# Cross attentions with three units in flight, one accumulator bank, one preparation bank, and normalization on query rows

### What does this kernel compute?

```python
# layer 0 (masked): weights of the softmax are multiplied by a side input, and there is an output projection
q = split_heads(ln(x) @ wq + bq); k = split_heads(ctx @ wk + bk); v = split_heads(ctx @ wv + bv)
attn = softmax(q @ k.T / sqrt(dh) + neg(mask)) * group_prob
x = x + merge_heads(attn @ v) @ wo + bo
...
# layer 1 (not masked): plain softmax, no output projection
x = x + merge_heads(softmax(q @ k.T / sqrt(dh)) @ v)
```

### What was edited?

Scores get banks 0 to 5, so that TensorE issues the scores of unit u+3 before the sums of unit u. Sums and denominators share bank 6: the matrix of ones becomes `den_ones`, nine columns of which the last is one, so that the masked denominator lands in the ninth row of each head's block. All preparation steps of the next batch go through bank 7, at fixed units of the batch (`AT_...`), each waiting for the one before it to be read. The context rows and side inputs are loaded into two buffers in turn. In the unmasked layer VectorE takes over the copies of the transposed context. The sums are transposed to query rows, and the reciprocal is taken of the 16 denominators of a row (128x16); `wo_rows`, `spread_den` and the identity's copy in DRAM go away, and the masked layer transposes the result once more for its output projection.

```diff
-        wo_rows = sb("wo_rows", [P, RT, D])
-        ctx_rows = sb("ctx_rows", [P, CPG, D])
+        ctx_rows = sb("ctx_rows", [P, 2, CPG, D])
...
-        gp = sb("gp", [P, GK])
+        wo, attT = sb("wo", [P, D]), sb("attT", [P, BT])
+        gp = sb("gp", [P, 2, GK])
...
+        AHEAD = 3
+        AT_KEYS, AT_VALUES, AT_SIDES, AT_ROWS = (1, 8, 19, 26), (3, 10, 21, 28), (5, 12, 23, 30), (6, 17, 24, 31)
+        AT_LIVE, AT_QUERIES, AT_OUTPUTS, AT_SPREAD = 9, 13, 15, 16
...
 # TensorE
+        def score(u):
...
+            if u >= AHEAD:
+                pe.wait_ge(exp_out, n - AHEAD + 1)
...
-                    bank[2 * hf + t][:, rr * 2 * P:(rr + 1) * 2 * P],
+                    bank[2 * (u % AHEAD) + half][:, rr * 2 * P:(rr + 1) * 2 * P],
...
-                    bank[5][32 * j:32 * j + 32, 2 * hf * P:(2 * hf + 2) * P], ones32[:],
+                    bank[6][32 * j:32 * j + DH + 1, 2 * hf * P:(2 * hf + 2) * P], den_ones[:],
...
-                    last = nc.tensor.matmul(bank[4][32 * j:32 * j + VW, r * P:(r + 1) * P],
+                    last = nc.tensor.matmul(bank[6][32 * j:32 * j + VW, r * P:(r + 1) * P],
...
+        def values_step(b, g):
+            n = G0 + b * GPB + g
+            if b:
+                pe.wait_ge(k2_out, n + 1)
...
+        def sides_step(b, g):
...
+                if b:
+                    pe.wait_ge(v_out, m + 1)
...
+        def outputs(b):
+            pe.wait_ge(acc_out, B0 + b + 1)
...
+            for r in range(RT):
+                last = nc.tensor.transpose(bank[7][:, r * P:(r + 1) * P], num[:, b, r * P:(r + 1) * P], ident[:])
+            last.then_inc(num_turned, 1)
...
+        for b in range(B):
+            for t in range(NU):
+                if b * NU + t + AHEAD < B * NU:
+                    score(b * NU + t + AHEAD)
...
+                mix(b * NU + t)
+                if b + 1 < B:
+                    if t in AT_KEYS:
+                        keys_step(b + 1, AT_KEYS.index(t))
+                    if t in AT_VALUES:
+                        values_step(b + 1, AT_VALUES.index(t))
...
 # VectorE
+        def outputs(b):
+            dve.wait_ge(num_turned, B0 + b + 1)
+            by_head = bank[7].rearrange("p (h s) -> p h s", h=H)
+            nc.vector.reciprocal(rden[:], by_head[:, :, DH]).then_inc(den_inverted, 1)
+            dve.wait_ge(den_inverted, B0 + b + 1)
+            nc.vector.tensor_tensor(att_rows[:, b, :].rearrange("p (h d) -> p h d", h=H),
+                                    by_head[:, :, 0:DH], bcast(rden[:], 2, DH), ALU.mult).then_inc(attended, 1)
...
 # after the last unit
-        nc.vector.reciprocal(den[:, b, :], bank[5 if masked else 0][:]).then_inc(attended_steps, 1)
...
+        nc.vector.reciprocal(rden[:], by_head[:, :, DH]).then_inc(den_inverted, 1)
```

More of the change, by code:

```diff
@@ L594, in load @@
                         sp.dma_start(dst, src).then_inc(w_in, 16)
-                    sp.dma_start(ctx_rows[:], rows_dram[0]).then_inc(ctx_in, 16)
+                    for m in range(2):
+                        sp.dma_start(ctx_rows[:, m, :, :], rows_dram[m]).then_inc(ctx_in[m], 16)
                     if masked:
@@ L670, in _ @@
                     @block.gpsimd
                     def _(pool):
[L672 to L675, removed]
+                        if not masked:
                             nc.gpsimd.memset(v[:, :, :, :, DH:VW], 1.0).then_inc(rings_ready, 1)
-                    AFTER = (2, 5, 7)
-                    def is_last(g):
-                        return isinstance(g, int) and g == GPB - 1
@@ L683, in rows_bank @@
[L683 to L687, removed]
                     @block.tensor
                     def _(pe):
-                        pe.wait_ge(rings_ready, 2 * layer + 2)
-                        if layer == 0:
-                            pe.sem_inc(mixed_out, MIXED_AHEAD)
                         def turn(m):
-                            if not isinstance(m, int) or m >= GPB:
+                            b, g = divmod(m - 1, GPB)
@@ L734, in values_step @@
                                 for c in range(CPG):
-                                    last = nc.tensor.transpose(bank[6][:, c * P:(c + 1) * P],
-                                                               gp[:, c * P:(c + 1) * P], ident[:])
+                                    last = nc.tensor.transpose(keys_bank(b)[:, c * P:(c + 1) * P],
+                                                               gp[:, m % 2, c * P:(c + 1) * P], ident[:])
                                 last.then_inc(sides_turned, 1)
-                        def rows_step(b, g):
-                            if not (b + 1 == B and is_last(g)):
-                                turn(b * GPB + g + 1)
@@ L751, in queries @@
                             last.then_inc(q_turned, 1)
-                        def score(b, n, c, hf):
-                            pe.wait_ge(exp_out, n - 1 + EXP_AHEAD)
+                        def outputs(b):
+                            pe.wait_ge(acc_out, B0 + b + 1)
+                            if b + 2 < B:
+                                pe.wait_ge(q_parts_out, 2 * (B0 + b + 3))
+                            elif masked:
+                                pe.wait_ge(gpT_out, NGL)
+                            else:
+                                pe.wait_ge(v_out, G0 + NGL)
+                            for r in range(RT):
+                                last = nc.tensor.transpose(bank[7][:, r * P:(r + 1) * P], num[:, b, r * P:(r + 1) * P],
+                                                           ident[:])
+                            last.then_inc(num_turned, 1)
@@ L756, in score @@
                             for rr in range(2):
-                                for t in range(2):
-                                    rows = slice(64 * t, 64 * t + 64)
+                                for half in range(2):
+                                    rows = slice(64 * half, 64 * half + 64)
                                     last = nc.tensor.matmul(
-                                        bank[2 * hf + t][:, rr * 2 * P:(rr + 1) * 2 * P],
+                                        bank[2 * (u % AHEAD) + half][:, rr * 2 * P:(rr + 1) * 2 * P],
@@ new lines, in _ @@
+                            for t in range(NU):
+                                if masked and b and t == 0:
+                                    act.wait_ge(mixed_out, U0 + b * NU)
+                                    nc.scalar.activation(num[:, b - 1, :], bank[6][:], ACT.Copy).then_inc(acc_out, 1)
+                                if b * NU + t + AHEAD < B * NU:
+                                    exponentials(b * NU + t + AHEAD)
+                                if b + 1 < B:
+                                    if t in AT_KEYS:
+                                        keys_step(b + 1, AT_KEYS.index(t))
+                                    if t in AT_SIDES:
+                                        sides_step(b + 1, AT_SIDES.index(t))
+                                    if t == AT_QUERIES:
+                                        queries(b + 1)
+                                    if t == AT_SPREAD:
+                                        spread_queries(b + 1)
+                                    if masked and t in AT_ROWS and (b + 1) * GPB + AT_ROWS.index(t) + 1 < NGL:
+                                        rows_copy((b + 1) * GPB + AT_ROWS.index(t) + 1)
+                                if b + 1 == B and t == AT_BOUNDS:
+                                    act.wait_ge(checked, 3 * layer + 1)
+                                    nc.scalar.activation(q_abs[:], bank[7][:], ACT.Abs).then_inc(q_abs_out, 1)
@@ L1134, in _ @@
                         live_queries(0)
+                        if not masked:
+                            rows_copy(0)
                         for g in range(GPB):
                             keys_step(0, g)
+                            if g + 1 < GPB and not masked:
+                                rows_copy(g + 1)
                             values_step(0, g)
@@ L1142, in _ @@
                         if masked:
-                            first_weights(0, 0)
-                            first_weights(0, 1)
+                            for u in range(AHEAD):
+                                weigh(u)
+                        else:
+                            rows_copy(GPB)
                         for b in range(B):
-                            if b >= 1 and not masked:
-                                dve.wait_ge(mixed_out, last_mixed(b - 1))
-                                nc.vector.tensor_copy(num[:, b - 1, :], bank[4][:]).then_inc(acc_out, 1)
@@ L1160, in _ @@
-                            if b >= 1 and not masked:
-                                dve.wait_ge(den_spread, b)
-                                nc.vector.reciprocal(den[:, b - 1, :], bank[5][:]).then_inc(attended_steps, 1)
-                                dve.wait_ge(attended_steps, D0 + b)
```

(44 more changed lines are left out.)

489 lines of the change are left out of this document (231 added, 258 removed).

### What does the profiler show before the change?

The page is one execution under the profiler, slowest core; times in us unless marked ns, Lnnn a source line. Parts: engine busy times, 40 slices in busy tenths (PEclk is TensorE's granted clock), DMA queues, the critical chain, the costliest instruction groups (busy, mean ns, idle before and its releaser), DMA issues. The chain is left out here.

```text
span 790.0 us, 18445 instructions
## 1 busy us (share of the span) xinstructions
PE 629.4 (80%) x7825; PEld 378.2 (48%) x7825; DVE 382.5 (48%) x607; ACT 395.6 (50%) x495; POOL 14.3 (2%) x34
## 2 busy tenths in 40 slices
PE   2658898898998984489759995599999979534597
PEld 1424454454554543346758664345555544313365
DVE  2338597688889995123271444312232331434144
ACT  1336576675687860153213221388988878202221
POOL 2000000000000000000000001000000000010000
PEclk9779899998999998689959996889999998956699
DMA  3299369656236000952000002755656550001300
GB/s 78 83 162 239 84 108 225 150 82 101 63 68 109 3 2 2 228 199 96 1 2 1 1 0 61 134 82 107 109 109 108 96 81 3 1 18 62 99 1 14
DMA packets 54997, 62.62 MB, mean 79 GB/s; under 512 B 10280, under 2 KB 36864, under 8 KB 53888
## 3 DMA queue, kind: packets, MB, share of 16 engines
q1 hardware_dynamic: 54912, 61.40, 37.1%
HBM read 50.57 MB, written 10.81 MB: 78 GB/s over the span
## 5 line engine op out<-in xcount | busy, mean ns | idle before, releaser
L1048 DVE TENSOR_TENSOR xa_g_ring<-xa_e_ring,xa_gpT 128x1024 f32<-128x1024 f32 x128 | 153.2, 1217 | 46.9 <-ACT xa_e_ring L930 28.8
L930 ACT ACTIVATE xa_e_ring<-banks,xa_neg 128x1024 f32<-128x1024 f32 x128 | 142.0, 1114 | 28.1 <-PE banks L759 26.9
L930 ACT ACTIVATE xa_e_ring<-banks 128x1024 f32<-128x1024 f32 x128 | 122.1, 1033 | 15.2 <-PE banks L759 15.1
L759 PE MATMUL banks<-xa_q_blocks,xa_kstack 64*128 64x256 f16 x1024 | 103.4, 282 | 6.9 <-DMA xa_kstack<-k_scratch 3.0
L782 PE MATMUL banks<-xa_g_ring,xa_v 128*8 128x128 f32 x2048 | 82.6, 278 | 12.3 <-DVE xa_g_ring L1048 9.5
L774 PE MATMUL banks<-xa_e_ring,ones 128*32 128x256 f32 x1024 | 83.5, 398 | 2.0 <-ACT xa_e_ring L930 2.0
L782 PE MATMUL banks<-xa_e_ring,xa_v 128*9 128x128 f32 x2048 | 82.6, 281 | 0.0
L782 PEld LDWEIGHTS banks<-xa_g_ring,xa_v 128*8 128x8 f32 x2048 | 55.5, 91 | 43.5 <-DVE xa_g_ring L1048 18.2
L759 PEld LDWEIGHTS banks<-xa_q_blocks,xa_kstack 64*128 64x128 f16 x1024 | 29.8, 95 | 76.2 <-issue 50.9
L1019 DVE SCALAR_TENSOR_TENSOR xa_k<-banks,xa_bk,xa_k 128x512 f16<-128x512 f32 x32 | 24.0, 751 | 80.9 <-ACT xa_k L895 80.7
L782 PEld LDWEIGHTS banks<-xa_e_ring,xa_v 128*9 128x9 f32 x2048 | 43.9, 91 | 28.8 <-issue 27.9
(11 more groups left out here) (286 smaller groups left out, 771.0 us busy)
## 6 DMA issues: line engine op xcount, KB each, us to landing
xa_kstack<-k_scratch SPq DMA_DIRECT2D x128, 128.0 KB, 5.8
xa_ctx_rows<-in_ctx_dram SPq DMA_DIRECT2D x32, 256.0 KB, 4.1
k_scratch<-xa_k SPq DMA_DIRECT2D x32, 256.0 KB, 2.5
xa_gp<-in_fside_BxSxS_dram SPq DMA_DIRECT2D x16, 256.0 KB, 4.5
xa_mask_rows<-in_mask_BxSxS_ik_dram SPq DMA_DIRECT2D x4, 1024.0 KB
xa_next_rows<-in_mask_BxSxS_ik_dram SPq DMA_DIRECT2D x4, 896.0 KB
ret_lam_scratch<-ret_lam SPq DMA_DIRECT2D x4, 512.0 KB, 4.0
ret_lamw<-ret_lam_scratch SPq DMA_DIRECT2D x4, 512.0 KB, 5.1
```

Of the source, the lines that this page charges most:

```text
L759: last = nc.tensor.matmul(bank[2 * hf + t][:, rr * 2 * P:(rr + 1) * 2 * P], cols(kstack[rows, b % 2, 2 * hf + rr, :], c, P), q_blocks[rows ...
L930: nc.scalar.activation(e_ring[:, k, :, :].rearrange("p (r c) t -> p r (c t)", r=2), banks[:, 2 * (k % 2):2 * (k % 2) + 2, :], ACT.Exp, bia ...
L1048: nc.vector.tensor_tensor(g_ring[:, k, :, :], e_ring[:, k, :, :], bcast(weights, 1, 8), ALU.mult).then_inc(weighted_out, 1)
```

### What were the times without the change?

| | us |
|---|---|
| median of the runs | 791.57 |
| the profiled execution, its time | 791.7 |
| its span in the trace | 790.0 |
| TensorE matmuls busy | 629.4 (80%) |
| VectorE busy | 382.5 (48%) |
| ScalarE busy | 395.6 (50%) |
| masked layer, first scores issued to last product started | 52.1 to 298.0 |
| unmasked layer, first exponential started to last one started | 513.9 to 676.8 |
| mean of one exponential, masked and unmasked | 1.114 and 1.033 |
| mean of one product with the side input | 1.217 |

### What happened to the run time?

Change in run time: -5.5%.

The changed kernel takes 744.58 us (median of 4 runs, 743.97 to 746.12) against 788.12 us before (4 runs): a ratio of 0.9446 with a 95% interval of 0.9408 to 0.9483. The span of the profiled execution went from 790.0 to 742.3 us; the profiled execution before lies some 4 us above its median, so the two traces are 47.7 us apart where the medians are 43.5.

| us | before | after | difference |
|---|---|---|---|
| ahead of the first norm | 6.39 | 5.63 | -0.8 |
| masked cross attention, norm to norm | 308.9 | 276.4 | -32.5 |
| ... up to its first exponential | 46.4 | 41.0 | -5.4 |
| ... first to last exponential ("the masked stretch") | 241.3 | 219.5 | -21.8 |
| ...

What follows compares the result with a forecast made beforehand. The prediction took TensorE to bound both cross attentions, with added waits in the masked layer. It took 23 + 11 + 8 + 8 + 3 = 53 us off 791.6 us and forecast 738 us, range 712 to 765 us.

Steps and rivals of the forecast that it cites:

- 23 us for the waits for the product, by the third unit: Masked cross attention: a third unit in flight removes most of TensorE's 18.2 us and 9.5 us waits, about 23 us.
- The prediction's remark that the change does not cut TensorE's own work: Masked cross attention: once the waits go, TensorE's own work is left, uncut by the change, with VectorE close behind.
- 11 us in the unmasked layer, half of the scores' waits for exponentials and for the stacked keys: Unmasked cross attention: about half of 19.6 us waiting for exponentials and 3.3 us for stacked keys goes, 11 us.
- ScalarE's copies, which the prediction counted as help: Unmasked cross attention: ScalarE losing its copies helps cut the scores' waits, within the 11 us; no size of its own.
- 8 us at the ends: After each layer's last unit: transposing and inverting 128x16 values saves 6 us in the unmasked layer, 2 us in the masked.
- 8 us for double-buffered loads: First batch's preparation in both layers: double-buffered loads save 8 us, an estimate without a profile row.
- 3 us at the start: Start of the kernel: dropped constants save 3 us, an estimate without a profile row.
- The way it could have been slower: Single preparation bank: TensorE stands about 0.9 us at some 84 steps, costing 75 us, about 814 us; slower by over 2%: 0.03.
- The sum of 53 us: Whole kernel: the terms 23 + 11 + 8 + 8 + 3 us, taken off 791.6 us.

### Why the size was nearly right and the mechanism was not

The main cause of the measured 43.5 us (788.12 to 744.58) is not the third unit in flight that the prediction put first. With that unit alone taken away the kernel took 752.34 us, so 37.0 us of gain remained. The gain is the sum of several parts, and most of it lies in the masked layer (32.5 of the 47.7 us between the two traces): between that layer's first and last exponential the time in which TensorE had no matmul fell from 21.6 to 7.0 us, and its matmuls took 7.2 us less, with a granted clock of 0.99 in place of 0.96. VectorE's work taken away from the ends of the batches, loads that are issued earlier, and a shorter normalization at the end did more together (7.5, 8.9 and 10.8 us) than the third unit (6.2 us).

What single parts are worth, by runs that took away or added them alone (in both layers, from the first instruction of a layer's norm to that of the next block's):

- Early loads into two buffers, added alone to the kernel before (with the masked layer's mask rows issued early enough): 5.9 + 3.0 = 8.9 us.
- VectorE's reciprocals, product and row comparisons away from the end of a batch: with two units in flight, putting these back made the masked layer 7.5 us longer. The reciprocals and the product alone cost 4.8 us there with three units in flight.
- The third unit, taken away alone: 3.7 + 2.5 = 6.2 us in the two layers, 7.8 us between the medians.
- The endings, read from the two traces and not from a run of their own: from the copy of the sums to x, 11.65 to 3.5 us in the unmasked layer and 8.4 to 5.7 us in the masked one, 10.8 us.
- Together these are 33.4 of the 47.7 us between the spans. They were measured in different kernels and need not add up: the 3.0 us of early loads in the unmasked layer did not come back when the changed kernel got the old order of loads.
- Of the rest 2.2 us are read from the waits at the start of a batch, where TensorE waits for one copy of the sums in place of two (4.5 to 2.3 us), and an estimated 2.4 us from the narrower matrix of ones (0.62 in place of 0.64 us a unit). Some 8 us in the masked layer stay. They fit the placing of the other preparation steps: with VectorE's reciprocals, product and row comparisons back at their old units but the other steps at the new ones, TensorE's stalls at the end of the second batch were 1.27 and 0.50 us in place of 2.18 and 0.72 us, and the clock did not fall. Neither the placing nor the matrix of ones was tried by itself, so this part is argued and not shown.

Point by point:

- **23 us for the waits for the product, by the third unit.** From its first to its last exponential the masked layer got 21.8 us shorter, so the size looks right, but that is luck, for two steps failed. The first is the sum itself: the prediction added up 18.2 us of TensorE's weight loads and 9.5 us of its matmuls, and these are the same stalls counted twice (one stall at 178.95 us stands in the lists as 2.67 and as 2.18 us). The matmuls stood 9.5 us for products in all, so less than half of the 23 us could come from this standing. The second is "a third unit in flight gives each product one more unit of time, so I expect most of that sum [...] to go". With two units in flight in the changed kernel the same stretch was 222.9 us, 3.4 us above that with three. The waits were not a steady shortage of one unit: in the trace before they stood at the ends of batches, where VectorE did a row comparison of 2.28 us and reciprocals of 0.94 us between the products. A group of waits in sum says how long, not when; a timeline of the longest ones would have shown it. The prediction's remark that the change does not cut TensorE's own work is not quite right either: the matrix of ones got narrower.
- **What a stall costs.** The prediction counted only the standing. At the end of the stall of 2.18 us the granted clock fell to 0.50, its level of 1.2 GHz, and a unit's sums took 1.04 in place of 0.62 us. The Trainium skill, "TensorE: Matmul & The Clock Gate", in its part on the HAM clock gate, says that the array's clock is halved by default and released by activity; the trace agrees, with 0.50 from 180 to 184 us.
- **11 us in the unmasked layer, half of the scores' waits for exponentials and for the stacked keys.** From its first to its last exponential the unmasked layer got 4.9 us shorter, 2.1 of them by the third unit. The step that failed is to take the wait of a weight load for time lost: the scores' weight loads waited 19.6 us for exponentials, but the matmuls stood only 1.5 us for them, and in the whole stretch TensorE had no matmul for 8.4 us (162.9 - 154.5). The weight loads still wait 15.0 us after. TensorE, busy 151.3 of 158.0 us, is the bound, and ScalarE's copies, which the prediction counted as help, are worth nothing: back on ScalarE the stretch took 157.0 us. The wait for stacked keys (3.3 us of the weight loads, 3.0 of the matmuls) did go.
- **8 us at the ends.** It was 10.8 us, 8.1 in the unmasked layer. The reciprocal of 128x512 took 3.36 us and that of 128x16 takes 0.26 us. The term was too small because it left out the wait ahead of that reciprocal in the unmasked layer: VectorE stood 3.27 us there, while TensorE first did 24 matmuls of the earlier batches (2.92 us) and then spread the denominators. The Trainium skill, "VectorE: DVE Perf Modes", section "First, the fixed hardware budget", says that a reciprocal is an iterated divide; the trace agrees as far as it goes, with 3.36 us beside 0.69 us for a product of the same 128x512.
- **8 us for double-buffered loads.** 8.9 us when added alone to the kernel before. The size is luck, as it was an estimate without a row: in the first batch's preparation, which the prediction named, lie 5.3 us of it (46.4 to 41.6 us and 36.6 to 36.1 us), and the rest is in the stretches behind.
- **3 us at the start.** It was 0.8 us (the first norm starts at 5.63 in place of 6.39 us).
- **The way it could have been slower**, TensorE standing 0.9 us at each of some 84 steps of the single preparation bank, for 75 us: between the masked layer's exponentials TensorE waited 2.1 us for the values' step and 2.1 us for the queries' step to be read, and no other step of the bank shows a wait of that size. The steps stand several units apart, so their evictions were done in time.

The sum of 53 us was 9.5 us above the 43.5 us between the medians. Against the 47.7 us between the two traces it was 5 us too high: 6 us too much in the unmasked layer and 2 us at the start, 3 us too little at the ends. That the total came out near is in good part luck, since its largest term was made up of stalls counted twice and given to the wrong cause.

### What carries over to other kernels?

Ask of a sum of waits whether the engine stood in them, and when. Weight loads waited 19.6 us here where the matmuls stood 1.5 us, and one stall of TensorE shows both as a wait of the weight loads and as one of the matmuls. Stalls at fixed places call for moving the work that stands there rather than for another buffer, and here TensorE paid for one a second time through its clock (1.04 in place of 0.62 us for a unit's sums). Before adding a unit in flight, try what spreading the side work of the slower engine gives; here the third unit was worth 3.4 of the 21.8 us by which the masked layer got shorter between its first and last exponential. Where the program that issues the loads waits for one thing, every load behind that wait is late too: with the old order of loads in the changed kernel TensorE once stood 22.59 us for a side input that way.

### What was not expected of the hardware?

The length of a stall alone did not tell whether TensorE's clock fell. In the kernel before the granted clock went to 0.50 at the end of a stall of 2.18 us (178.95 us), and stayed at 1.00 around one of 1.80 us (245.33 us). With early loads added, the sums behind a stall of 2.18 us still took 0.62 us, and the clock fell only with the next stall, of 1.80 us. With VectorE's reciprocals, product and row comparisons back at their old units in the changed kernel, and two units in flight, the stalls were 1.27 and 0.50 us and the clock stayed at 1.00.

The last stall named for the kernel before, and the granted clock there (third number from the end):

```profile
245.33 0.62 PE L782 MATMUL banks<-xa_g_ring,xa_v 128*8 128x128 f32 x16 [1.80 <-DVE xa_g_ring L1048]
...
244.00:248.00 4.00, 2.67 (x40) 1.99 (x44) 4.00 (x6) 1.34 (x2) 0.00 (x0) 1.00 0.49 156
248.00:252.00 4.00, 2.79 (x56) 1.35 (x50) 3.81 (x4) 3.24 (x5) 0.00 (x0) 1.00 0.83 124
```

A load of 256 KB lands a median 4.5 us after its issue (side inputs, both kernels), but with the old order of loads in the changed kernel, behind the mask rows (two loads of 1024 KB and two of 896 KB by the profile, issued from 148.78 us on), a side input issued at 154.10 us let TensorE go on only at 170.16 us, 16 us later. The kernel before shows the same: a side input issued behind the mask rows at 65.6 us landed 18 us later, TensorE stood 2.88 us for it at 84.02 us, and the granted clock was 0.50 from 84 to 88 us.

In the kernel before with early loads the two sets of mask rows were issued 20 to 30 us later, and VectorE stood 9.25 and 6.75 us for them; this cost more than the 9 us that the loads gain, and the kernel took 795.69 in place of 781.41 us.
